# Two PSUM copies of a small-head attention trade engines between VectorE and ScalarE

## What was changed

The copy of three rows of turned maxima (once per head, 128 in all) goes from ScalarE, where it stood between the second and the third exponential, to VectorE, where it stands last in the step, behind the fourth row maximum. The copy of the summed outputs (once per four heads, 32 in all) goes from VectorE, where it stood between the second and the third row maximum, to ScalarE, between the second and the third exponential. The initial counts of three semaphores move with them.

```diff
@@ scalar
-            act.sem_inc(mt_read, 1)
+            act.sem_inc(og_read, 1)
+            act.sem_inc(pv_done, 2)
@@
                 if live(h - 3):
                     exponentials(h - 3, (0, 1))
-                if live(h - 1):
-                    i = h - 1
-                    act.wait_ge(mt_full, b * H + i + 1)
-                    act.copy(qp[MR:MR + 3, i % H, :], m_ps[MR:MR + 3, :]).then_inc(mt_read, 1)
+                if h % 4 == 3 and live(h - 11):
+                    g = (h - 11) // 4
+                    act.wait_ge(pv_done, b * G + g + 3)
+                    act.copy(og[:, :], o_ps[:, :]).then_inc(og_read, 1)
                 if live(h - 3):
                     exponentials(h - 3, (2, 3))
@@ vector
-            v.sem_inc(pv_done, 2)
-            v.sem_inc(og_read, 1)
+            v.sem_inc(mt_read, 1)
@@
                 if live(0):
                     row_max(0)
                     row_max(1)
-                if h % 4 == 3 and live(h - 11):
-
-                    g = (h - 11) // 4
-                    v.wait_ge(pv_done, b * G + g + 3)
-                    v.tensor_copy(og[:, :], o_ps[:, :]).then_inc(og_read, 1)
@@
                 if live(0):
                     row_max(2)
                     row_max(3)
+                if live(h - 1):
+                    i = h - 1
+                    v.wait_ge(mt_full, b * H + i + 1)
+                    v.tensor_copy(qp[MR:MR + 3, i % H, :], m_ps[MR:MR + 3, :]).then_inc(mt_read, 1)
```

## The computation

```python
# layer 0                                        # layer 1
attn = jnp.einsum('bnhd,bmhd->bhnm', q, k)*scale  # logits = einsum(q, k)*scale + fourier_bias
attn = jax.nn.softmax(attn, axis=-1)              # logits = where(causal, logits, -inf); softmax
out = jnp.einsum('bhnm,bmhd->bnhd', attn, v).reshape(b, n, c)
out = out @ proj_w + proj_b                       # out @ Wout.T
```

## Where the time went without the edit

| | |
|---|---|
| median of 3 executions | 2365.99 us (2364.34 to 2368.93) |
| the profiled execution's own time | 2367.4 us |
| its span | 2365.6 us |
| PE busy | 1987.4 us (84%) |
| DVE busy | 1521.3 us (64%) |
| ACT busy | 987.0 us (42%) |
| POOL busy | 561.5 us (24%) |
| 760 to 840 us (layer 1), PE / DVE / ACT / POOL busy of 80 us | 75.65 / 51.01 / 50.51 / 32.88 us, granted clock 1.00 |
| 250 to 330 us (layer 0), the same | 73.31 / 57.43 / 54.10 / 30.25 us, granted clock 0.98 |

### One profiled run, no edit

The page is one execution under the profiler, slowest core; times in us unless marked ns, Lnnn a source line. Parts: engine busy times, 40 slices in busy tenths (PEclk is TensorE's granted clock), DMA queues, the critical chain, the costliest instruction groups (busy, mean ns, idle before and its releaser), DMA issues. The chain is left out here.

```text
span 2365.6 us, 32522 instructions
## 1 busy us (share of the span) xinstructions
PE 1987.4 (84%) x9817; PEld 1046.1 (44%) x9817; DVE 1521.3 (64%) x4680; ACT 987.0 (42%) x2316; POOL 561.5 (24%) x967
## 2 busy tenths in 40 slices
PE   5588997359929995678818999999999999899998
PEld 3222333326615553323314444444444444356666
DVE  5466775236727665377876777777777777755554
ACT  3256664014417662332113333333333333257776
POOL 1468520220024330101100000000000000057776
PEclk9579998559969997789958999999999999999999
DMA  7522110531042110000004434445122221243332
GB/s 241 133 47 36 29 53 1 217 140 35 21 57 51 40 30 4 26 0 1 0 2 116 113 89 120 104 101 122 55 64 70 61 74 45 76 139 120 115 124 90
DMA packets 140868, 175.14 MB, mean 74 GB/s; under 512 B 15336, under 2 KB 117905, under 8 KB 140062
## 3 DMA queue, kind: packets, MB, share of 16 engines
q1 hardware_dynamic: 126718, 139.93, 20.8%
q0 software_dynamic: 10272, 23.73, 4.9%
q10 hardware_dynamic: 3712, 9.44, 1.3%
HBM read 118.58 MB, written 54.48 MB: 73 GB/s over the span
## 5 line engine op out<-in xcount | busy, mean ns | idle before, releaser
L2488 DVE SCALAR_TENSOR_TENSOR x<-f_m,f_gs,x 128x128 f32<-128x128 f32 x1024 | 349.5, 344 | 95.7 <-PE f_m L2332 88.7
L584 DVE TENSOR_REDUCE a_nmax<-a_s 128x1 f32<-128x512 f32 (+3 forms) x512 | 278.7, 585 | 185.5 <-PE a_s L397 98.9
L2488 DVE SCALAR_TENSOR_TENSOR f_val<-f_m,gate,f_val 128x128 f32<-128x128 f32 x896 | 304.8, 343 | 95.2 <-PE f_m L2332 76.2
L2110 POOL TENSOR_SCALAR a_lg<-a_lg,a_rinv 128x256 f32<-128x256 f32 (+1 forms) x256 | 210.8, 845 | 492.0 <-DVE a_rinv L2147 491.6
L2332 PE MATMUL f_m<-f_wo,f_oT 128*128 128x512 f32 x512 | 260.3, 593 | 1.1 <-DVE x L2488 1.0
L2332 PE MATMUL f_m<-f_wv,xnT 128*128 128x512 f32 x512 | 260.8, 593 | 0.1
L497 ACT ACTIVATE a_pT<-a_st 128x512 f32<-128x512 f32 (+3 forms) x512 | 229.0, 520 | 43.9 <-PE a_st L420 21.4
L394 PE MATMUL a_s<-t_kp,t_qp 96*128 96x512 bf16 (+3 forms) x512 | 169.2, 366 | 42.9 <-DMA t_kp<-parts 39.3
L417 PE MATMUL a_st<-t_qp,t_kp 99*128 99x512 bf16 (+3 forms) x512 | 164.4, 356 | 2.1 <-ACT a_pT L497 2.1
L2332 PEld LDWEIGHTS f_m<-f_wo,f_oT 128*128 128x128 f32 x512 | 96.7, 190 | 122.7 <-issue 110.9
L504 ACT CAST t_qp<-a_m 3x512 bf16<-3x512 f32 x128 | 74.0, 578 | 168.0 <-PE a_m L405 167.4
(11 more groups left out here) (388 smaller groups left out, 3566.2 us busy)
## 6 DMA issues: line engine op xcount, KB each, us to landing
a_rel<-band SPq DMA_DIRECT2D x64, 512.0 KB, 4.4
band<-f_hole POOLq DMA_DIRECT2D x16, 1032.0 KB, 10.5
f_wv<-f_wv_in SPq DMA_DIRECT2D x32, 512.0 KB, 3.6
f_wo<-f_wo_in SPq DMA_DIRECT2D x32, 512.0 KB, 3.5
band<-f_rows SPq DMA_DIRECT2D x64, 256.0 KB, 4.1
w_gate_up<-f_wgu_in ACTq DMA_DIRECT2D x4, 1536.0 KB, 13.7
t_qp<-parts SPq DMA_DIRECT2D x192, 32.0 KB
t_kp<-parts SPq DMA_DIRECT2D x192, 32.0 KB
```

The lines of the kernel that those rows point to most:

```text
L584: v.tensor_reduce(nmax[:, h % 4, qt:qt + 1], s_ps[(b * H * QT + u) % R][:, 0:n], AX.X, ALU.max, negate=True)\
L2110: last = pool.tensor_scalar(lg[:, g % 2, half, p, c0:c0 + n], lg[:, g % 2, half, p, c0:c0 + n], rinv[:, g % 2, p, qt:qt + 1], None, ALU.mult)
L2488: ins = v.scalar_tensor_tensor(out, ps[:, e * P:(e + 1) * P], gate, out, ALU.mult, ALU.add)
```

## Timing with the edit

Run time went up by 1.4%.

The changed kernel took 2400.76 us (median of 4 executions, 2399.23 to 2404.7) beside 2367.46 us of the kernel before in the same rounds: ratio 1.0145, 95% interval 1.0127 to 1.0163, or about 34 us slower. The span of the profiled execution is 2402.9 us (2365.6 us before).

What follows compares the result with a forecast made beforehand. TensorE was taken to set the pace in both attention stages, by its own work and short buffer waits. +19, +10 and -6 gave +23 us, less 5 gave +18 us: 2384 us, range 2362 to 2402.

Steps and rivals of the forecast that it cites:

- the late step: One step in four, VectorE also dividing outputs: maxima's copy delays row maximum, score banks and TensorE, +10 us.
- The outputs' copy: On ScalarE behind the second exponential, it ends 0.45 to 0.7 us later, delaying TensorE's values product: +19 us.
- The other steps: In most steps VectorE sat idle for 1.5 us, so the maxima's copy ends before the next row maximum: free.
- The credits: Time given back: third exponential starts sooner, 0.05 us per head, -6 us; GpSimd and banks catch up, -5 us.
- The second credit: GpSimd and the banks catch up on part of each TensorE stall in the attention stages: 5 us back.
- The strongest case for the other side: ScalarE's 0.58 us maxima copy holds TensorE's turned scores every head; 0.2 us per head back, 2350 us; chance faster 0.12.

## Afterwards

### Why the prediction was wrong

The forecast was a loss, from two late copies, and too small: 2384 us with a range to 2402 (+18 us), where about +34 us was measured (ratio 1.0145). The range still holds the time, at its edge; the change that was forecast is about half of the measured one. Three steps of its sum failed: it took the maxima's copy to be free in most steps and charged the late step through the score banks alone, where TensorE's idle time ahead of everything that writes the copy's own bank grew by 10.3 us; it gave back 11 us, where the waits that shrank gave 5.4; and it had no term for TensorE's own work, which took 9 us longer.

**The main cause.** Two copies end too late for TensorE, which takes its matmuls in order. (1) On ScalarE the copy of the outputs stands behind two exponentials, and the next values product may not start before it: TensorE's idle time there is 30.3 us, 15.8 before. With the same engines and the same work, and that copy only put ahead of the exponentials, the kernel took 2376.5 us in place of 2400.8 (ratio 1.0051 against 1.0145): 22 us. (2) The copy of the turned maxima on VectorE costs another 15 us beside that, and as far as the intervals tell (some 4 us) all of it in one step of four. With both copies moved, the outputs first, and only that step's copy back on ScalarE, the ratio went from 1.0051 to 0.9987. The outputs' copy by itself, first on ScalarE, gives back 3 us (0.9986); 22 and 15 less 3 are the 34.

**The ledger of the profiled executions** (2402.9 us against 2365.6, 37.3 us apart; one execution each). TensorE's idle time grew by 14.5 us ahead of the values product (+19 forecast), by 8.7 us ahead of the scores (+10 forecast), and by 10.3 us ahead of the transposes and the projection, which write the bank that the maxima's copy reads (nothing forecast). It shrank by 3.8 us ahead of the turning of the maxima and by 1.6 us ahead of the turned scores (-5 and -6 forecast). The busy time of the same matmuls grew by 9 us (nothing forecast).

**The outputs' copy: +19 us forecast, and right where it moves alone.** It was to end 0.45 to 0.6 us later in layer 0 and 0.7 us later in layer 1, 32 times. Moved by itself to that place, TensorE's wait grew from 0.90 to 1.40 us in most groups of layer 0 and from 0.16 to 0.94 us in the ordinary groups of layer 1, in all from 15.8 to 34.3 us: 18.5 us. The kernel became 15 us slower, while the wait for the split of the maxima fell by 3.8 us, and 18 us slower than when the copy is put first (1.0063 against 0.9986). Beside the other move the wait grew by less, to between 1.02 and 1.12 us in layer 0 and to 0.79 us in layer 1. That fits with exponentials that start sooner once no copy of the maxima stands ahead of them; no run shows it by itself. The place is then still worth 22 us. One reading was slightly off: in layer 0 the second exponential ended at 249.67 and not at 249.8, as the row of three stops at the edge of the window that it was read from.

**The late step: +10 us forecast, 15 us measured. The path was incomplete.** The forecast saw that VectorE runs late in the step in which it divides the outputs, and charged half of the copy's 0.68 us, 32 times, to TensorE's wait for score banks. That wait is there, and has the size forecast. With both copies moved and the outputs first, the timeline of VectorE and TensorE reads:

```profile
806.13 1.15 DVE L584 TENSOR_REDUCE a_nmax<-a_s 128x1 f32<-128x384 f32 x2
...
807.30 0.70 DVE L630 CAST t_qp<-a_m 3x512 bf16<-3x512 f32 x1
...
808.03 1.68 DVE L584 TENSOR_REDUCE a_nmax<-a_s 128x1 f32<-128x128 f32 x4
...
808.38 0.39 PE L394 MATMUL a_s<-t_kp,t_qp 96*128 96x512 bf16 x1 [0.17 <-DVE a_nmax L584]
```

VectorE goes without a gap from the late maxima through the copy into the next head's maxima, and the scores wait for the first of them; in all 8.4 us, and 1.2 us with this step's copy on ScalarE. What the forecast left out is the other reader of the lateness: once per batch the projection follows in that same step, and it writes the bank that the copy reads. In the changed kernel, and then in the kernel before:

```profile
801.58 0.38 PE L405 MATMUL a_m<-ident_bf,a_m 128*3 128x128 bf16 x4
...
802.46 0.70 DVE L630 CAST t_qp<-a_m 3x512 bf16<-3x512 f32 x1
...
803.26 0.46 PE L477 MATMUL a_m<-a_wo,a_oT 128*128 128x128 f32 x2 [0.91 <-issue]
```

```profile
784.45 0.46 PE L477 MATMUL a_m<-a_wo,a_oT 128*128 128x128 f32 x2 [0.32 <-issue]
```

The turned maxima were complete at 801.96; VectorE reached their copy half a microsecond later, and TensorE stood idle 0.91 us (0.32 us at the same place before). Over the kernel that is 5.4 us against 1.5. With this step's copy back on ScalarE these two waits fell by 7.2 us (8.4 to 1.2) and 3.8 us (5.3 to 1.5), but the wait for the split of the maxima grew by 3.5 us (8.8 to 12.3), so that waits account for about half of the 15 us. In the two profiled executions the rest is busy time: for the same matmuls of layer 1 TensorE took 211.5 us at a granted clock of 0.93, and 203.1 us at 0.96. Whether the move brought that about is open; the last section has what the runs show of it.

**The other steps: free, by the forecast.** In time they were: with 96 of the 128 copies on VectorE the ratio is 0.9987 and with 56 it is 0.9981, intervals overlapping, beside 0.9986 with none. But TensorE's idle time ahead of the transposes of outputs, 7.0 us before, is 11.3 us with the 96 and 7.0 us with the 56, so they were not free in its waits.

**The credits: -6 us and -5 us forecast.** The third exponential starts sooner without the copy ahead of it, and TensorE was to gain 0.05 us per head from that. There was not so much to gain: before the change TensorE waited 2.1 us in all for a bank of turned scores, and 0.5 us after it. The second credit, GpSimd and the banks catching up while TensorE is held elsewhere, is there in the waits ahead of the turning of the maxima, 3.8 us in all (9.4 to 4.4 us put to GpSimd's split, and 1.3 to 2.5 us put to "issue").

**The strongest case for the other side** was that ScalarE's copy between maxima and exponentials holds TensorE in every head, so that its leaving gives 0.2 us per head, 26 us in all. The 2.1 us that TensorE waited for turned scores' banks leave no room for that, and with only that copy moved to VectorE the kernel took 2393.4 us, 30 us more than before. It is refuted. These 30 us are twice the 15 us that the same copy costs where the outputs are copied first on ScalarE. A part may be that VectorE then reaches the outputs' copy later too: TensorE's wait for it grows from 15.8 to 19.3 us; the rest is open.

**That VectorE is simply too full** was the rival after the result. In that same run it looked right. But load doesn't decide: with 96 of the 128 copies on VectorE, 67 us of work at 0.70 us each and 22 us of outputs' copies less, the kernel was as fast as with none (0.9987 and 0.9986).

The Trainium skill, page "VectorE: DVE Perf Modes", section "The TRN2 errata", puts a VectorE operation from PSUM to SBUF at 120 cycles plus one per element at 0.96 GHz, where no perf mode divides the elements, and one of ScalarE at 172 plus one per element at 1.2 GHz; an estimate from it is 658 ns and 570 ns for 512 elements. The trace agrees within 6%: the two copies took 681 and 697 ns in the mean on VectorE, and 599 and 578 ns on ScalarE. So the durations of the copies were no source of the error; by duration alone the change adds only 0.12 us per head and takes off 0.08 us per group.

### What to carry to other kernels

When a copy that frees a buffer changes engines, write down what stands ahead of it in the new engine's order in each kind of step, and the time at which it then ends; the engine's busy share says little. Put it first in the step if its input was ready in the step before: here that place, with no other difference, is worth 18 to 22 us of 2400. And look for the one step in a period in which the new engine is already late, for every writer and reader of what it then releases; here 32 of 128 copies bore the cost of the move, as far as the times tell. Before giving time back in a forecast, look up how long TensorE waits for that buffer at all: here it was 2.1 us, and 6 us were given back.

### What the runs showed of the hardware

TensorE's granted clock fell for a few microseconds behind the projection in layer 1, and a long wait ahead of the projection is not needed for that. Windows of the changed kernel (us, busy of each engine, granted clock), from 802 us with the wait of 0.91 us and the projection, and the 4 us that follow:

```profile
802.00:808.00 6.00, 5.09 (x25) 3.53 (x25) 1.42 (x3) 0.55 (x2) 1.79 (x5) 0.80 0.04 11
808.00:812.00 4.00, 4.00 (x29) 2.48 (x28) 3.09 (x6) 1.64 (x4) 0.82 (x4) 0.50 0.00 0
```

The stretch behind the same projection in the kernel before, with the wait of 0.32 us:

```profile
788.00:792.00 4.00, 3.84 (x43) 2.27 (x44) 3.92 (x10) 2.98 (x7) 0.82 (x4) 1.00 0.04 14
```

Granted 0.50 is the lower of its two levels, 1.2 GHz, and 1.00 is 2.4 GHz. These two alone suggest that the longer wait brings the clock down. But with both copies moved, the outputs first, and 72 of the 128 maxima's copies back on ScalarE, the wait is as short as before the change and the clock fell all the same:

```profile
773.96 0.46 PE L477 MATMUL a_m<-a_wo,a_oT 128*128 128x128 f32 x2 [0.33 <-issue]
...
776.50:782.50 6.00, 6.00 (x36) 3.83 (x36) 3.20 (x6) 1.40 (x4) 0.75 (x4) 0.50 0.04 11
```

Behind the first three projections of layer 1 the clock fell in nine cases of nine where the wait was 0.86 to 0.91 us, in three profiled kernels, and in eight cases of fifteen where it was 0.32 or 0.33 us, in five. One of the eight is in the kernel before, behind its second projection (0.50 from 840.5 to 843.5 us).

The three groups of heads in layer 1 that hold one of these projections took 58.5 us (20.2, 18.4, 19.9) in the changed kernel and 48.3 us (15.6, 17.1, 15.6) before: 10.2 us more, of which three times the growth of an ordinary group explains 3.3 us and the wait ahead of the projection up to 1.8 us. That leaves some 5 us at places where the clock was low, most of the 7.2 us by which TensorE's busy time grew in that layer. The lower clock is shown; that the change brought it about is not, and the kernel of the last two rows, with as low a clock in layer 1 (0.93), was the fastest of all at 2360.25 us.
